# A graph network on one core: layer 0's weights alone made up front, and streams started 26 slots apart

## The chip, the cores and the metric

The kernel runs on one core of one Trainium2 chip. The metric is the device time of one execution in microseconds (us); the time given for a kernel is the median of several executions.

The core has five engines, each with its own instruction queue worked through in order: PE (TensorE, matmuls), DVE (VectorE), ACT (ScalarE), POOL (GpSimd) and SP (SyncE, which issues most transfers). They wait for one another by semaphores. An instruction that waits holds up everything behind it on its engine.

## What is computed

128 graphs of 128 nodes with 128 features pass two blocks, each with a norm ahead and a residual around it. Cut to what matters:

```python
h = maximum(layernorm(x), 0)
for l in range(5):                       # first block, gated graph network
    m   = h @ weight[l]
    agg = einsum('bij,bid->bjd', adj != 0, m)
    h   = gru_cell(agg, h, w_ih, w_hh, b_ih, b_hh)
x = x + h * nodemask[..., None]
h = maximum(layernorm(x), 0)
agg = epsilon * h + adj @ h              # second block
h = silu(rmsnorm(agg @ W1 + b1) * rms_weight)
return x + h @ W2 + b2
```

## The kernel before

**Tiling.** Four graphs form a group (GRAPHS); its state is one 128x512 tile, features on partitions. There are 32 groups. Float32 values are kept as two float16 halves (`..._parts`, HI and LO), so that a product takes three float16 matmuls: HI with HI, LO with HI, HI with LO. `weight[l]` and `w_ih` are multiplied once at the start into `w_agg[l]`, so that a layer has one aggregation and then the gates.

**Streams.** Three streams (0, 1, 2) work on groups m = 3n + s, with their own PSUM banks `b_g` and `b_a`. The second block ("tail") uses the two shared banks `b_p` and `b_q`. A group's first norm, first node and state tiles are made in `prepare`; its adjacency is made ready for the tail in `begin`.

**The order of the work.** Every engine runs the same loop over slots (`schedule`). A layer has 39 slots (STEP), five layers 195 (SPAN), a phase is 65 (GAP). The tables `AT_LAYER` and `AT_TAIL` say at which slot an engine issues which step; between engines only semaphores count, so the numbers set an order on each engine and nothing else. In phase k (round i = k // 3, stream j = k % 3) group k starts its layers. The three streams stand 65 slots apart:

```python
for age in range(STREAMS):
    s, n, at_t = (j - age) % STREAMS, i if age <= j else i - 1, t + GAP * age
```

The tail of group m is issued in phases m+3 and m+4, after its five layers; `prepare` of a group one phase before it starts. Phases 0 to 2 so have no tail, and three streams run only from phase 2 on. At the end phase 32 has two streams, phase 33 one and phase 34 none.

**A layer on PE** (names of the steps in `AT_LAYER`): `hidden_r_hi`, `hidden_r_lo` (old state into gate r), `agg_of_hi`, `agg_of_lo` (eight 128-column matmuls into `b_a`; ACT and DVE make `agg_parts` from it), `input_r` (closes gate r; ACT makes `rgate`), `input_n`, `hidden_n` (DVE then makes `reset_hn`, which frees the bank), `gate_z` (six matmuls). DVE follows with `npre`, z times state, `nmix` and `state`; ACT writes the high half of `state_parts`, POOL the low half (`state_lo`), and SP turns both by DMA transposes into `node_parts` for the next layer.

**A tail**: `back` (PE turns the state back), x1 on DVE, statistics, norm, `sums`, `gram`, `mean_sq`, four chunks (PE) each followed by `normed` (DVE), a sigmoid (ACT), a product (POOL) and two halves, then four projections, `xout` and the store. `back` of the next group waits for all four `normed` of this one, since they share `b_q`.

**Setup.** PE waits for all of w_ih, gru weights, w_hh, W1 and the mask (`w_loaded`), turns them all, and makes five products and W1's Gram matrix. DVE makes everything that follows from them, `w_agg`, `gram`, `w1` and `w2` halves included, before its first `agg_parts`. `xin`, `first_node_parts`, `first_state_parts` and `first_state` exist once and are shared by the streams.

## Time and profile before

| what | value |
|---|---|
| runs | 1089.64, 1090.19, 1093.98 us; median 1090.19 |
| the profiled execution's own time | 1094.51 us |
| its span, first to last instruction | 1092.7 us |
| PE, DVE, ACT, POOL busy | 94%, 88%, 73%, 72% of the span |
| mean granted TensorE clock | 0.97 of full |

The profiled execution is 4.3 us longer than the median of the runs. The matmuls' ends are modelled, so PE busy is not PE at its peak. The granted clock has two levels, 1.00 (2.4 GHz) and 0.50 (1.2 GHz); a value between them is a mean over a stretch.

### The profile page before, as it was taken

To read this page: it belongs to the slowest core of one execution; us is meant where nothing else is said; L and a number is where in the kernel's file an instruction comes from. 1 tells how busy PE (TensorE), PEld (TensorE's weight loads), DVE (VectorE), ACT (ScalarE), POOL (GpSimd) and SP (SyncE) were. 2 spreads that over 40 slices of the span, in tenths; PEclk is the share of its full clock that TensorE was granted. 3 is DMA by queue.
4 is the path that set the end of the run, shared out by engine and by line. 5 is a ranking of instruction groups with operands and counts; after the bars stand their busy time and mean duration, and the time that the engine had idled before them with its cause. 6 is when DMAs were issued, how large, how long until landed. Compare 5 with 4: busy or idle time off the path is not lost.

```text
span 1092.7 us, 21765 instructions
## 1 busy us (share of the span) xinstructions
PE 1022.5 (94%) x7250; PEld 568.1 (52%) x7250; DVE 959.4 (88%) x2074; ACT 797.4 (73%) x1480; POOL 789.4 (72%) x712
## 2 busy tenths in 40 slices
PE   5688999999999999999999999999999999999876
PEld 3134555555555555555555555555555555554433
DVE  5479998999999999999999999999999999997742
ACT  2256787778877878788778787787778777886642
POOL 1234877788787777787787777877877778876664
PEclk9699999999999999999999999999999999999975
DMA  5134343433433433333334433333334333332210
GB/s 127 35 64 87 73 93 79 87 79 87 80 90 81 96 89 78 81 83 78 91 82 91 96 76 87 75 79 86 86 86 96 80 84 77 87 73 54 49 30 20
DMA packets 279032, 86.07 MB, mean 79 GB/s; under 512 B 211024, under 2 KB 278736, under 8 KB 278992
## 3 DMA queue, kind: packets, MB, share of 16 engines
q1 hardware_dynamic: 278992, 85.58, 35.3%
q8 instruction: 20, 0.33, 0.1%
q14 instruction: 20, 0.16, 0.1%
HBM read 26.81 MB, written 8.39 MB: 32 GB/s over the span
## 4 chain that ended last, share of the span: by engine, by line
PE 54%; DVE 28%; issue 7%; ACT 5%; DMA 3%; POOL 2%; DVEq 1%; SPq 0%; POOLq 0%; ACTq 0%
PE b_g L874 30%; DVE reset_hn L727 6%; PE b_a L874 5%; PE b_q L874 5%; DVE nmix L747 4%; DVE normed L803 4%; PE b_a L885 3%; ACT b_g L550 2%; PE b_q L977 2%; PE b_p L1003 2%; DVE ln_stats L688 2%; DMA node_parts<-state_parts 2%; DVE state L753 2%; DVE x L769 2%; DVE b_a L741 2%
## 5 line engine op out<-in xcount | busy, mean ns | idle before, releaser
L874 PE MATMUL b_g<-state_parts,w_state 128*128 128x512 f16 x1152 | 330.9, 382 | 19.8 <-DVE reset_hn L727 14.7
L874 PE MATMUL b_g<-agg_parts,w_agg 128*128 128x512 f16 x960 | 265.0, 384 | 7.9 <-ACT agg_parts L542 4.8
L468 POOL TENSOR_TENSOR active<-normed,sigm 128x512 f32<-128x512 f32 x128 | 163.0, 1274 | 116.9 <-ACT sigm L589 116.9
L442 POOL TENSOR_TENSOR state_parts<-state,state_parts 128x512 f16<-128x512 f32 x160 | 185.7, 1160 | 63.0 <-ACT state_parts L561 62.9
L874 PEld LDWEIGHTS b_g<-state_parts,w_state 128*128 128x128 f16 x1152 | 105.4, 100 | 154.1 <-DVE reset_hn L727 46.5
L561 ACT ACTIVATE state_parts<-state 128x512 f16<-128x512 f32 x160 | 99.8, 624 | 106.5 <-DVE state L753 106.5
L472 POOL TENSOR_TENSOR active_parts<-active,active_parts 128x512 f16<-128x512 f32 x128 | 161.0, 1258 | 14.4 <-ACT active_parts L593 14.4
L874 PEld LDWEIGHTS b_g<-agg_parts,w_agg 128*128 128x128 f16 x960 | 91.4, 98 | 111.0 <-DVE agg_parts L721 16.1
L554 ACT ACTIVATE ncand<-npre,bih_in 128x512 f32<-128x512 f32 x160 | 114.8, 718 | 40.9 <-DVE npre L734 40.7
L874 PE MATMUL b_a<-agg_parts,w_agg 128*128 128x512 f16 x480 | 132.0, 384 | 0.0
L727 DVE SCALAR_TENSOR_TENSOR reset_hn<-b_g,hn_bias,rgate 128x512 f32<-128x512 f32 x160 | 120.0, 750 | 12.7 <-PE b_g L874 10.2
L545 ACT ACTIVATE rgate<-b_g,gate_bias 128x512 f32<-128x512 f32 x160 | 109.8, 686 | 18.0 <-PE b_g L874 16.3
L542 ACT ACTIVATE agg_parts<-b_a 128x512 f16<-128x512 f32 x160 | 93.5, 585 | 32.4 <-PE b_a L885 32.4
L550 ACT ACTIVATE b_g<-b_g,gate_bias 128x512 f32<-128x512 f32 x160 | 104.9, 655 | 16.4 <-PE b_g L874 13.1
L803 DVE SCALAR_TENSOR_TENSOR normed<-b_q,b_scaled,rms_rows 128x512 f32<-128x512 f32 x128 | 95.5, 746 | 23.3 <-PE b_q L874 15.9
L721 DVE TENSOR_TENSOR agg_parts<-b_a,agg_parts 128x512 f16<-128x512 f32 x160 | 108.5, 678 | 8.2 <-ACT agg_parts L542 8.2
L1003 PE MATMUL b_p<-w,active_parts 128*128 128x128 f16 x1536 | 109.8, 222 | 4.9 <-POOL active_parts L472 4.9
L734 DVE TENSOR_TENSOR npre<-b_a,reset_hn 128x512 f32<-128x512 f32 x160 | 109.6, 685 | 4.4
L874 PE MATMUL b_q<-sum_parts,w 128*128 128x512 f16 x384 | 108.2, 392 | 5.1 <-DVE normed L803 3.8
L753 DVE SCALAR_TENSOR_TENSOR state<-nmix,b_a 128x512 f32<-128x512 f32 x160 | 109.3, 683 | 2.5
L747 DVE SCALAR_TENSOR_TENSOR nmix<-b_g,ncand 128x512 f32<-128x512 f32 x160 | 108.9, 681 | 0.0
L741 DVE TENSOR_TENSOR b_a<-b_g,state 128x512 f32<-128x512 f32 x128 | 89.1, 696 | 21.7 <-ACT b_g L550 21.2
(114 smaller groups left out, 1682.4 us busy)
## 6 DMA issues: line engine op xcount, KB each, us to landing
xin<-in_x_dram SPq DMA_DIRECT2D x32, 256.0 KB, 3.0
adj_in<-in_adj_dram SPq DMA_DIRECT2D x32, 256.0 KB, 3.0
xres<-in_x_dram SPq DMA_DIRECT2D x32, 256.0 KB, 3.2
out_dram<-xout SPq DMA_DIRECT2D x32, 256.0 KB, 3.2
node_parts<-state_parts SPq DMA_TRANSPOSE x256, 2.4
w_in<-in_L_gnn_W_dram SPq DMA_DIRECT2D x2, 256.0 KB, 4.6
first_state_parts<-first_node_parts SPq DMA_TRANSPOSE x32, 3.5
adjT_parts<-adj_parts SPq DMA_TRANSPOSE x32, 3.1
```

The costliest lines, as they stand in the source:

```text
L442: pool.tensor_tensor(state_parts[s][:, LO, :], state[s][:, :], state_parts[s][:, HI, :], ALU.subtract).then_inc(h_lo[s], 1)
L468: pool.tensor_tensor(active[c][:, :], normed[c][:, :], sigm[c][:, :], ALU.mult)\
L472: pool.tensor_tensor(active_parts[c][:, LO, :], active[c][:, :], active_parts[c][:, HI, :], ALU.subtract).then_inc(active_lo, 1)
L550: act.activation(zgate[s][:, :], b_g[s][:, :], ACT.Sigmoid, bias=gate_bias[:, UPD:UPD + 1], scale=1.0 / GATE_SCALE).then_inc(z_ready[s], 1)
L554: act.activation(ncand[s][:, :], npre[s][:, :], ACT.Tanh, bias=bih_in[:, NEW:NEW + 1], scale=1.0 / GATE_SCALE).then_inc(n_ready[s], 1)
L727: dve.scalar_tensor_tensor(out=reset_hn[s][:, :], in0=b_g[s][:, :], scalar=hn_bias[:, 0:1], in1=rgate[s][:, :], op0=ALU.add, op1=ALU.mult)\
L741: dve.tensor_tensor(zstate[s][:, :], zgate[s][:, :], old[:, :], ALU.mult)\
L747: dve.scalar_tensor_tensor(out=nmix[s][:, :], in0=zgate[s][:, :], scalar=-1.0, in1=ncand[s][:, :], op0=ALU.add, op1=ALU.mult).then_inc(nmi ...
L753: dve.scalar_tensor_tensor(out=state[s][:, :], in0=nmix[s][:, :], scalar=-STATE_SCALE, in1=zstate[s][:, :], op0=ALU.mult, op1=ALU.add)\
L803: dve.scalar_tensor_tensor(out=normed[c][:, :], in0=b_q[:, :], scalar=b1_scaled[:, c:c + 1], in1=rms_rows[:, :], op0=ALU.add, op1=ALU.mult)\
L874: ins = pe.matmul(out[:, :], w[:, wp, g * P:(g + 1) * P], parts[:, ap, :], start=(first and k == 0), stop=(last and k == len(which) - 1))
L1003: ins = pe.matmul(b_p[:, g * P:(g + 1) * P], active_parts[c][:, part, g * P:(g + 1) * P], w2[:, wp, c, :], start=(c == 0 and part == HI an ...
```

## The change

1. **Setup.** x of group 0 is loaded first. Only w_hh, w_ih and the gru weights are turned ahead, only the product of layer 0 is made (layer 1's follows at once), and the first state of group 0 comes from PE transposes instead of a DMA transpose. The products and halves of layers 1 to 4 lie in phase 0, the mask, W1's transposes and the Gram matrix in phase 1, the halves of W1 and W2 in phase 2. Their multiplication with `rms_w_rows` goes from DVE to POOL, their high halves from DVE to ACT. The five small column loads go from SP's queue to ACT's.
2. **Streams.** They start LAG = 26 slots apart. A stream's round is still 195 slots long, and tails and `begin` stay where they were (phases of 65 slots). `prepare` now runs two phases ahead; group 1's is issued five slots at a time at the start of phase 0 (HASTE), beside group 2's.
3. **Buffers.** `xin`, `first_node_parts`, `first_state_parts` and `first_state` get one copy for each stream, and a fifth layer's halves go to `final_parts`, so that a tail may read them while the stream is in its next group.
4. **Tables.** Nearly all numbers of `AT_LAYER` and `AT_TAIL` are new.

The diff, cut to its core (of the tables two lines):

```diff
 STREAMS = 3
 STEP = 39
+LAG = 26
+HASTE = 5
...
-    hidden_r_hi=3, hidden_r_lo=13, agg_of_hi=8, agg_of_lo=9, input_r=15, input_n=16, hidden_n=19, gate_z=25,
+    hidden_r_hi=7, hidden_r_lo=9, agg_of_hi=12, agg_of_lo=12, input_r=17, input_n=20, hidden_n=21, gate_z=29,
...
-                nxt = (j + 1) % STREAMS, i + (j + 1) // STREAMS
+                ahead = (j + 2) % STREAMS, i + (j + 2) // STREAMS
...
-                    for age in range(STREAMS):
-                        s, n, at_t = (j - age) % STREAMS, i if age <= j else i - 1, t + GAP * age
+                    for s in range(STREAMS):
+                        at_t = GAP * j + t - LAG * s
+                        n = i if at_t >= 0 else i - 1
                         if exists(s, n):
-                            layer(s, n, at_t // STEP, at_t % STEP)
+                            layer(s, n, at_t % SPAN // STEP, at_t % STEP)
...
-                    if exists(*nxt):
-                        prepare(*nxt, t)
+                    if isinstance(i, int) and i == 0 and j == 0:
+                        for q in range(HASTE * t, min(HASTE * t + HASTE, GAP)):
+                            prepare(1, 0, q)
+                    if exists(*ahead):
+                        prepare(*ahead, t)
...
             act.preload_act_table_set("sigmoid_and_others")
+            with nc.allow_non_contiguous_dma(reason="bias columns of a few hundred numbers, once"):
+                act.dma_start(bih_in[:, :], b_ih.rearrange("(g p) -> p g", p=P)).then_inc(bias_loaded, 16)
+                act.dma_start(bhh_in[:, :], b_hh.rearrange("(g p) -> p g", p=P)).then_inc(bias_loaded, 16)
...
                 if at_layer(q, "state_hi"):
-                    if l == 0 and not (isinstance(n, int) and n == 0):
+                    new = state_parts[s] if l < LAYERS - 1 else final_parts[s]
+                    if l == LAYERS - 1 and not is_first(n, 0):
...
                     act.wait_ge(h_ready[s], k)
-                    act.activation(state_parts[s][:, HI, :], state[s][:, :], ACT.Copy).then_inc(h_hi[s], 1)
+                    act.activation(new[:, HI, :], state[s][:, :], ACT.Copy).then_inc(h_hi[s], 1)
...
             def setup():
                 pe.wait_ge(consts_ready, 1)
-                pe.wait_ge(w_loaded, 16 * 5)
+                pe.wait_ge(w_hh_loaded, 16)
                 for g in range(3):
-                    pe.transpose(b_g[0][:, g * P:(g + 1) * P], w_ih_in[:, g, :], ident[:, :])
+                    ins = pe.transpose(b_g[1][:, g * P:(g + 1) * P], w_hh_in[:, g, :], ident[:, :])
+                ins.then_inc(w_hh_turned, 1)
...
+                for g in range(GRAPHS):
+                    pe.wait_ge(norm_ready[0], g + 1)
+                    ins = pe.transpose(b_a[0][:, g * P:(g + 1) * P], ln_out[0][:, g, :], ident[:, :])
+                ins.then_inc(x_turned, 1)
+                pe.wait_ge(w_ih_copied, 1)
+                pe.wait_ge(gru_copied, 2)
+                product(0)
+                pe.wait_ge(w_state_ready, 1)
```

Three places of the order. First DVE from the end of its setup to the first `reset_hn` (names end in the stream's number; for `w_agg` in the layer's). Before:

```order
L714 TENSOR_SCALAR edges1<-adj_in1 128x512
L714 TENSOR_SCALAR edges2<-adj_in2 128x512
L677 TENSOR_TENSOR w1_rms<-w1_in,rms_w_rows 128x512
L631 TENSOR_SCALAR w1<-w1_rms 128x512
L627 SCALAR_TENSOR_TENSOR w1<-w1_rms,w1 128x512
L631 TENSOR_SCALAR w2<-w2_in 128x512
L627 SCALAR_TENSOR_TENSOR w2<-w2_in,w2 128x512
L721 TENSOR_TENSOR agg_parts0<-b_a0,agg_parts0 128x512
L688 BN_STATS ln_stats0<-xin 128x6 x4
L727 SCALAR_TENSOR_TENSOR reset_hn0<-b_g0,hn_bias,rgate0 128x512
```

and now:

```order
L712 TENSOR_SCALAR hn_bias<-bhh_in 128x1
L724 BN_STATS ln_stats0<-xin1 128x6 x4
L730 BN_AGGR ln_mean_var0<-ln_stats0 128x2 x4
L738 TENSOR_SCALAR ln_out0<-xin1,ln_mean_var0,ln_rstd0 128x128 x4
L750 TENSOR_SCALAR edges1<-adj_in1 128x512
L743 SCALAR_TENSOR_TENSOR first_node_parts1<-ln_out0,first_node_parts1 128x512
L757 TENSOR_TENSOR agg_parts0<-b_a0,agg_parts0 128x512
L724 BN_STATS ln_stats0<-xin2 128x6 x4
L750 TENSOR_SCALAR edges2<-adj_in2 128x512
L680 SCALAR_TENSOR_TENSOR w_agg1<-b_q,w_agg1 128x384
L680 SCALAR_TENSOR_TENSOR w_agg2<-b_p,w_agg2 128x384
L763 SCALAR_TENSOR_TENSOR reset_hn0<-b_g0,hn_bias,rgate0 128x512
```

The halves of W1 and W2 are gone from there. Instead group 1's whole norm (`ln_stats0<-xin1` to `first_node_parts1`) stands ahead of stream 0's first `agg_parts0`.

Second PE in the middle of the kernel, around chunks 1 and 2 of a tail (`b_q<-sum_parts,w1`), with stream 0 at its `input_n`. Before:

```order
L874 MATMUL b_a0<-agg_parts0,w_agg4 128x512 x3
L874 MATMUL b_q<-sum_parts,w1 128x512 x3
L874 MATMUL b_g0<-state_parts0,w_state 128x512 x3
L885 MATMUL b_a2<-edges2,node_parts2 128x128 x8
L874 MATMUL b_q<-sum_parts,w1 128x512 x3
L874 MATMUL b_g0<-state_parts0,w_state 128x512 x3
L874 MATMUL b_g0<-agg_parts0,w_agg4 128x512 x3
L874 MATMUL b_g2<-state_parts2,w_state 128x512
L874 MATMUL b_g2<-agg_parts2,w_agg1 128x512 x3
L874 MATMUL b_a2<-agg_parts2,w_agg1 128x512 x3
```

and now:

```order
L942 MATMUL b_a0<-agg_parts0,w_agg4 128x512 x3
L942 MATMUL b_g2<-state_parts2,w_state 128x512 x2
L942 MATMUL b_g0<-state_parts0,w_state 128x512 x3
L942 MATMUL b_g2<-state_parts2,w_state 128x512
L953 MATMUL b_a2<-edges2,node_parts2 128x128 x8
L942 MATMUL b_q<-sum_parts,w1 128x512 x3
L942 MATMUL b_g0<-state_parts0,w_state 128x512 x3
L942 MATMUL b_g0<-agg_parts0,w_agg4 128x512 x3
L942 MATMUL b_q<-sum_parts,w1 128x512 x3
L942 MATMUL b_g2<-agg_parts2,w_agg3 128x512 x3
```

The single matmul of `hidden_r_lo` (`b_g2<-state_parts2`, without x3) has moved from behind `gate_z` to between `hidden_n` and the aggregation. The first chunk shown moved behind the aggregation, so that only the six matmuls of `gate_z` lie between it and the next.

Third PE in the last but one tail (group 30), from group 29's last projections to its first chunk. Before:

```order
L874 MATMUL b_g1<-state_parts1,w_state 128x512 x3
L1003 MATMUL b_p<-w2,active_parts1 128x128 x12
L1003 MATMUL b_p<-w2,active_parts2 128x128 x12
L874 MATMUL b_g1<-state_parts1,w_state 128x512 x3
L874 MATMUL b_g1<-agg_parts1,w_agg3 128x512 x3
L1003 MATMUL b_p<-w2,active_parts3 128x128 x12
L960 MATMUL b_q<-adjT_parts0,ln1_parts 128x128 x12
L874 MATMUL b_g1<-state_parts1,w_state 128x512 x2
L969 MATMUL b_p<-sum_parts,gram 128x512 x2
L971 MATMUL b_p<-sum_parts,gram 128x512
L885 MATMUL b_a1<-edges1,node_parts1 128x128 x8
```

and now:

```order
L942 MATMUL b_g1<-state_parts1,w_state 128x512 x3
L1082 MATMUL b_p<-w2,active_parts1 128x128 x12
L1082 MATMUL b_p<-w2,active_parts2 128x128 x12
L942 MATMUL b_g1<-state_parts1,w_state 128x512 x3
L942 MATMUL b_g1<-agg_parts1,w_agg4 128x512 x3
L1082 MATMUL b_p<-w2,active_parts3 128x128 x12
L1035 MATMUL b_q<-adjT_parts0,ln1_parts 128x128 x12
L1044 MATMUL b_p<-sum_parts,gram 128x512 x2
L1046 MATMUL b_p<-sum_parts,gram 128x512
L1052 MATMUL b_q<-ones,gram_prod 128x1 x4
L942 MATMUL b_q<-sum_parts,w1 128x512 x3
```

Before, stream 1 has more than a whole layer left here, and the tail's steps are laced with it; now its last hidden and gate matmuls stand at the head, and tail steps alone follow.

## Rows read from the trace of the kernel before

**Rows 1.** The page: PE's busy time, and its clock in 40 slices of the span

```profile
PE 1022.5 (94%) x7250; PEld 568.1 (52%) x7250; DVE 959.4 (88%) x2074; ACT 797.4 (73%) x1480; POOL 789.4 (72%) x712
...
PEclk9699999999999999999999999999999999999975
```

**Rows 2.** Busy time by stretches (from:to, us, busy us of each engine, PEclk, DMA share, GB/s)

```profile
27.00:47.00 20.00, 12.61 (x33) 3.61 (x33) 7.18 (x21) 5.25 (x9) 3.47 (x3) 0.51 0.18 41
75.00:101.00 26.00, 23.46 (x141) 11.57 (x140) 23.56 (x47) 17.61 (x29) 10.29 (x9) 1.00 0.42 82
301.80:549.80 248.00, 244.78 (x1802) 137.73 (x1801) 236.61 (x513) 197.00 (x369) 197.23 (x177) 1.00 0.38 85
1061.00:1089.00 28.00, 18.77 (x107) 11.07 (x104) 6.49 (x16) 9.60 (x19) 16.45 (x16) 0.53 0.03 10
...
180.00:185.00 5.00, 5.00 (x20) 2.47 (x19) 3.60 (x9) 2.12 (x4) 0.48 (x1) 0.70 0.40 112
...
985.00:995.00 10.00, 8.82 (x46) 4.63 (x45) 5.72 (x11) 4.79 (x8) 2.75 (x4) 0.83 0.22 52
```

**Rows 3.** Timeline of DVE: the x1 steps of groups 27 to 31

```profile
940.85 1.13 DVE L769 SCALAR_TENSOR_TENSOR x<-b_q,maskT,xres 128x128 f32<-128x128 f32 x4
971.71 1.13 DVE L769 SCALAR_TENSOR_TENSOR x<-b_q,maskT,xres 128x128 f32<-128x128 f32 x4
1004.99 1.13 DVE L769 SCALAR_TENSOR_TENSOR x<-b_q,maskT,xres 128x128 f32<-128x128 f32 x4
1032.29 1.13 DVE L769 SCALAR_TENSOR_TENSOR x<-b_q,maskT,xres 128x128 f32<-128x128 f32 x4 [0.93 <-PE b_q L948]
1059.65 0.61 DVE L769 SCALAR_TENSOR_TENSOR x<-b_q,maskT,xres 128x128 f32<-128x128 f32 x2 [2.02 <-PE b_q L948]
```

**Rows 4.** Timeline: stream 0's first and fifth state, a gate_z of phase 2

```profile
36.07 0.69 DVE L753 SCALAR_TENSOR_TENSOR state<-nmix,b_a 128x512 f32<-128x512 f32 x1
...
87.33 0.82 PE L874 MATMUL b_g<-state_parts,w_state 128*128 128x512 f16 x3 [0.48 <-DVE reset_hn L727]
...
96.12 0.69 DVE L753 SCALAR_TENSOR_TENSOR state<-nmix,b_a 128x512 f32<-128x512 f32 x1
```

**Rows 5.** Timeline of all engines, start to the first reset_hn

```profile
7.26 0.87 PE L842 MATMUL b_g<-ident,w_ih_in 128*128 128x128 f32 x3 [7.26 <-DMA mask_in<-in_nodemask_dram]
...
8.04 0.87 DVE L688 BATCH_NORM_STATS2 ln_stats<-xin 128x6 f32<-128x128 f32 x4 [6.30 <-DMA xin<-in_x_dram]
...
12.16 1.03 POOL L425 TENSOR_TENSOR ln_rstd<-ln_var,minus_half 128x4 f32<-128x4 f32 x1 [10.68 <-ACT ln_var L524]
...
13.30 1.12 DVE L702 TENSOR_SCALAR ln_out<-xin,ln_mean_var,ln_rstd 128x128 f32<-128x128 f32 x4 [0.34 <-POOL ln_rstd L425]
...
20.11 0.56 DVE L627 SCALAR_TENSOR_TENSOR w_agg<-b_g,w_agg 128x384 f16<-128x384 f32 x1 [0.49 <-ACT w_agg L518]
...
21.99 0.59 PE L874 MATMUL b_g<-first_state_parts,w_state 128*128 128x512 f16 x2
...
26.41 0.68 DVE L721 TENSOR_TENSOR agg_parts<-b_a,agg_parts 128x512 f16<-128x512 f32 x1
...
27.80 0.69 ACT L545 ACTIVATE rgate<-b_g,gate_bias 128x512 f32<-128x512 f32 x1 [4.14 <-PE b_g L874]
...
30.47 0.75 DVE L727 SCALAR_TENSOR_TENSOR reset_hn<-b_g,hn_bias,rgate 128x512 f32<-128x512 f32 x1 [2.60 <-PE b_g L874]
```

**Rows 6.** DMA issues from 0 to 30 us: count, KB each, median us to landing

```profile
adj_in<-in_adj_dram SPq DMA_DIRECT2D x3, 256.0 KB, 5.4
...
xin<-in_x_dram SPq DMA_DIRECT2D x2, 256.0 KB, 3.7
```

**Rows 7.** PE's waits from 382 to 710 us: total, times, longest

```profile
PE b_g L874 <- DVE reset_hn L727: 3.5, 14, 0.3
```

**Rows 8.** Timeline of PE: the last back and the last chunk

```profile
1059.01 0.61 PE L948 MATMUL b_q<-ident,state_parts 128*128 128x128 f16 x8 [3.37 <-POOL state_parts L442]
...
1082.08 1.46 PE L874 MATMUL b_q<-sum_parts,w 128*128 128x512 f16 x3 [0.85 <-DVE normed L803]
```

423 lines of the change are left out of this document (256 added, 167 removed).

## The prediction

> **What bounds the kernel now.** I read the page first: PE is busy for 94% of the span and the granted clock is at full level in nearly all slices [rows 1]. The table by stretches then shows three regimes. From 301.8 to 549.8 us, with three streams and a tail side by side, PE is busy for 244.78 of 248.00 us while DVE has 236.61 [rows 2]: PE is the bound, and about 0.4 us are idle per 31 us. One 65-slot stretch (a phase from here on) takes 30.9 us, the distance of two x1 steps, 940.85 to 971.71 [rows 3]. At the start one stream runs alone: from 27 to 47 us PE is busy for 12.61 of 20 us at a mean clock of 0.51, that is at 1.2 GHz nearly throughout [rows 2]. There the chain of one layer sets the time, not work: the first state of stream 0 comes at 36.07, its fifth at 96.12, so 15.0 us a layer (60.05 over 4), whether one, two or three streams run [rows 4]. At the end, from 1061 to 1089 us, one tail is left and PE is busy for 18.77 of 28 us, again near half clock (0.53) [rows 2].
>
> So the kernel pays for filling and draining. A tail can't start before its group's five layers are done, and phases 0 to 2 have none. What they do not do of the later streams' layers is done at the end, where PE is the bound or one stream is too few.
>
> **The change, part by part.**
>
> *1. Setup before the first layer.* Before, PE waits for the last of five weight loads until 7.26 us, turns all weights, makes all five products and W1's, and starts the first gate at 21.99. DVE does the rest of the setup in front of the first agg_parts, which starts at 26.41, and the first sigmoid starts at 27.80 [rows 5]. After the change x is loaded first and only layer 0's weights are made, but the orders of DVE and ACT put group 1's whole first norm ahead of stream 0's agg_parts. The chain, step by step: x is issued at about 0.7 and lands 3.7 us later [rows 6], at 4.4. Statistics 0.87, their joining 0.4, ACT's spread 0.2 and the weight copy before it, POOL's power 1.03 and the normalising 1.12 [rows 5] bring group 0's ln_out to about 9. Transposes, ACT's three copies of 0.6 each, the low half on DVE and the float32 copy bring the first states and layer 0's weights to about 13. Then statistics, joining, spread, power and normalising of group 1, the same rows again (about 4 us), and ACT's relu and DVE's low half (1.3 us) stand before agg_parts: it starts at about 18.4 instead of 26.41, a gain of 8.0. Between agg_parts and reset_hn DVE now has statistics (0.87), edges (0.42) and two weight halves (0.55 each), 1.5 us more than before; these fit in, because reset_hn starts 4.06 us after agg_parts and waits for PE meanwhile [rows 5]. Bounds for this part: 5 us, if the loads land as late as the adjacency loads did (5.4 us, [rows 6]) and one more wait of a POOL step follows, and 10 us.
>
> A rule speaks against one piece of this. The five small column loads move to ACT's queue and now leave beside the first x and weights. Before, they were issued last and no wait was seen for them. The Trainium skill (DMA: Bandwidth & Descriptors, Issuing engines are not separate DMA queues) says that transfers issued by different engines run on the same 16 DMA engines and interleave, and that only issue time is saved; the same page, Rules for kernel authors, adds that a strided last dimension becomes one descriptor per element. By it the first x would land later and the gain be nearer to 6 than 8; no row here shows these loads beside the first ones, and the lower bound above already holds that case.
>
> *2. The first three phases.* Before, they take one chain of 195 slots, 15.0 us a layer. The same chain of stream 0 sets them afterwards, but stream 1 comes in after 26 slots and stream 2 after 52. Their layers are work that PE has room for: in 75 to 101 us with three streams PE is busy for 23.46 of 26.0 us and DVE for 23.56 [rows 2]. DVE gets about 5 us more over the 75 us: four weight halves of 0.56 us [rows 5] and some ten smaller or like steps for the mask, the Gram matrix, W1 and W2. Most of it fits in its 2.4 us of room per 26; I charge 1 us. The clock costs more. At half level a group of three 512-column matmuls takes 1.46 us [rows 8], at full level 0.82 [rows 4], so three streams at half level run at PE's pace and not at the chain's. I charge 2 us. Front in sum: 8.0 - 1 - 2 = 5 us gained, between 0 (three layers at half level, each some 2 us over the pace, beside the lower bound of part 1 in half) and 10.
>
> On the clock the trace shows PE near 1.2 GHz (0.51) from 27 to 47 us, after it had waited for the agg_parts of 26.41 [rows 5], and at 2.4 GHz (1.00) with three streams from 75 to 101 [rows 2]. The Trainium skill (TensorE: Matmul & The Clock Gate, What's actually happening) calls the slow level the default and says that activity releases it; by it, three streams from about 34 us on would lift the clock earlier than before and the charge of 2 us would be a gain of about 1. My sum stays with the charge.
>
> *3. The steady phases.* Streams still stand 13 slots apart within a layer (26 and 52 against 65 and 130, modulo 39), so the order of one layer's steps is almost kept. What moves is hidden_r_lo, from after gate_z to between hidden_n and the aggregation. In the old order gate_z waits for reset_hn: 0.48 us at 87.33 [rows 4] in the first phases, and 3.5 us in 14 places between 382 and 710 [rows 7]. One 512-column matmul (about 0.2 us) now lies inside that wait. The other side: state halves must be ready earlier on POOL, and all tail steps stand elsewhere. All of PE's idle time is 3.22 us in 248 [rows 2], so 27 phases can gain at most 0.4 x 27 = 11 us. A loss has no such limit. I take 2.5 us, a quarter, as only one of several waits is touched and new neighbours may bring others. The new private buffers for first states take away waits that no row shows as ended by them, so I price them at nothing; what covers them is PE's own queue.
>
> *4. The end.* I count in x1 steps [rows 3]. Before: 30.9 us for phase 30, 33.3 for 31, 27.3 for 32 (two streams), 27.4 for 33 (one stream), and 33.0 from the last x1 to the end of the span, 151.9 in sum. The 33.3 holds a drop of the clock to 0.83 between 985 and 995 [rows 2]; without it I count 31.0, so 149.7. Now stream 2's last group ends 78 slots earlier and stream 1's 39. Phase 30 lacks a third of a layer (1.4 us): 29.5. Phases 31 and 32 have two streams each: 27.3 twice. Phase 33 has one stream for 26 slots only, then tails alone. How fast a lone tail runs is in [rows 8]: from its back at 1059.01 to its last chunk at 1082.08, plus 1.46, it is 24.5 us before the next back may start; I take 25. Then the same 33.0. Sum 142.1, a gain of 7.6, taken as 7.5, between 4 (tails alone as slow as the one-stream phase, phase 31 at 29) and 10.
>
> **Sum.** 5 + 2.5 + 7.5 = 15 us. The profiled execution took 1094.5 us (span 1092.7), which would give 1079.5. It lies 4.3 us over the median of 1090.2, about what its two drops of the clock (0.70 in 180 to 185, 0.83 in 985 to 995, [rows 2]) cost. I carry the 15 us to the median: **1075 us**.
>
> **The rivals.**
>
> *A. Front and end gain little, because other waits take over.* The front's chain runs on POOL's power steps and on DMA transposes, and the half clock lasts through two or three streams; phase 31 stays at 31. Then the front gives 1, the steady part 0, the end 4: 1085 us or a little more. For it: DVE has little room, and group 1's norm now stands ahead of stream 0. Against it: the setup that leaves the start is 14 us of PE's time between 7.26 and 21.99. Up to 5.5 us of gain, half a percent and about what a measurement of this kernel can tell from no change, it counts as no change.
>
> *B. Slower: chunk 2 waits for normed in every steady phase.* Before, chunk 1 is followed by a hidden gate, the aggregation and then chunk 2. Now only gate_z's six matmuls (1.3 us) lie between them, and DVE must do reset_hn, npre and normed in that time. If DVE is one step late there, 0.7 us, PE idles for that long; 27 phases cost 19 us, and with agg_parts and the next input_r late behind it up to 1.0 us, 27. Against the 12.5 us of front and end this gives 1097 us and up to 1105. It decides from 0.46 us a phase on. For it: DVE is at 95% in the steady stretch. Against it: the old order already has gaps as narrow, and their waits are 0.2 to 0.3 us.
>
> *C. The steady phases lose all their idle time.* If hidden_r_lo fills the wait and nothing else comes, 0.33 us a phase, 9 us instead of 2.5, come back: 1068 us. If the clock also returns to 2.4 GHz as soon as the third stream is in, the front's charge of 2 us becomes a gain of 1: 1065.
>
> *D. The change doesn't do what it says*, since other dependencies (the shared ln_out, the one x1) keep stream 1 until late: the front stays near 0, giving 1080 us. Group 1's preparation is at the very front of DVE's order, so I see little room for it.
>
> **How the numbers follow.** Forecast with its own spread (1069 to 1081) 0.55; C 0.16; D 0.07; A 0.15, of which half lies within half a percent; B 0.07. Faster by over 0.5% (below 1084.7): 0.55 + 0.16 + 0.07 + 0.07 = 0.85. Within: the other half of A and mild forms of B, 0.09. Slower: 0.06. The range reaches to a little beyond C's lower value and through A: 1063 to 1087.
>
> **What would show it.** Right: the first rgate at 19 to 21 us, the fifth state of stream 0 at 88 to 93 instead of 96.12, x1 steps 30.5 to 31 us apart in the middle, fewer waits of PE on reset_hn, two steps of about 27 and one of about 25 at the end. Wrong: waits on normed or POOL state_parts in the steady waits of PE, steps of 31.5 us or more, or a clock row at half level well past 45 us.

## The result

The changed kernel takes 1079.45 us (median of four runs, 1078.08 to 1079.65), beside 1091.05 us for the kernel before (1089.64 to 1093.98). The ratio is 0.9887 [0.9867, 0.9907]: 11.6 us faster. 1075 us were forecast, in a range of 1063 to 1087.

The profiled execution of the changed kernel took 1078.08 us (span 1076.2), 1.4 us below its median; that of the kernel before lies 3.5 us above the median of its own four. So the profiles differ by 16.4 us and the medians by 11.6: 16.4 - 3.5 - 1.4 = 11.5.

Cut at x1 of group 0 and x1 of group 27, the two spans read as follows (x1 is DVE L769 before and L805 now):

| stretch, us | before | now | gain | forecast |
|---|---|---|---|---|
| start to x1 of group 0 | 100.99 | 94.76 | 6.2 | 5 |
| x1 of group 0 to x1 of group 27 | 839.86 | 836.43 | 3.4 | 2.5 |
| x1 of group 27 to the end of the span | 151.85 | 145.01 | 6.8 | 7.5, and 2.3 for the clock |

Both later gains hold a short drop of the clock that only the old profile has (0.70 from 180 to 185 us, 0.83 from 985 to 995, [rows 2]). Run 8 below, which has the old order but for one step and neither drop, shows what they cost: its step around 180 us takes 31.99 us where the old profile has 33.74, and the one around 985 us 31.60 where it has 33.29, so 1.7 us each. Without them the middle gained about 1.7 us and the end about 5.1.

**The page.** PE is still busy for 94% of a shorter span. Its clock is at 9 tenths or more in 38 of 40 slices; the row answers to [rows 1]. The second slice, 27 to 54 us, has a busy digit of 8, before it had 6.

```profile
PE 1013.0 (94%) x7254; PEld 568.1 (53%) x7254; DVE 950.0 (88%) x2072; ACT 796.3 (74%) x1484; POOL 794.6 (74%) x712
...
PE   5898999999999999999999999999999999998856
...
PEclk9999999999999999999999999999999999999965
```

**Busy time by stretches.** The columns are those of [rows 2].

```profile
20.00:27.00 7.00, 6.07 (x21) 2.52 (x21) 5.19 (x18) 2.57 (x5) 3.18 (x3) 0.84 0.47 114
27.00:47.00 20.00, 17.08 (x99) 8.07 (x98) 16.39 (x32) 12.60 (x21) 6.02 (x6) 1.00 0.44 93
180.00:190.00 10.00, 9.45 (x65) 4.77 (x64) 8.99 (x15) 8.86 (x16) 9.00 (x8) 1.00 0.51 105
301.80:549.80 248.00, 246.47 (x1810) 139.20 (x1808) 235.36 (x515) 197.43 (x371) 199.78 (x177) 1.00 0.38 86
```

From 27 to 47 us PE does 99 matmuls in place of 33 (the counts behind its busy time), at a granted clock of 1.00 (2.4 GHz) in place of 0.51. From 301.8 to 549.8 us it is busy for 246.47 of 248 us, before for 244.78: half of its idle time is gone.

**The start**, a timeline of all engines: the loads PE waits for, stream 0's first layer, and its fifth state. It answers to [rows 4, 5].

```profile
5.63 0.87 PE L919 MATMUL b_g<-ident,w_hh_in 128*128 128x128 f32 x3 [5.63 <-DMA w_hh_in<-in_L_gnn_w_hh_dram]
8.92 1.11 PE L928 MATMUL b_a<-ident,gru_in 128*128 128x128 f32 x4 [1.32 <-DMA gru_in<-in_L_gnn_weight_dram]
...
19.30 0.68 DVE L757 TENSOR_TENSOR agg_parts<-b_a,agg_parts 128x512 f16<-128x512 f32 x1
...
20.83 0.69 ACT L584 ACTIVATE rgate<-b_g,gate_bias 128x512 f32<-128x512 f32 x1 [1.68 <-PE b_g L942]
...
27.29 0.69 DVE L789 SCALAR_TENSOR_TENSOR state<-nmix,b_a 128x512 f32<-128x512 f32 x1
...
89.35 0.69 DVE L789 SCALAR_TENSOR_TENSOR state<-nmix,b_a 128x512 f32<-128x512 f32 x1
```

agg_parts is written 7.1 us earlier than before (8.0 were forecast), the first gate comes 7.0 us earlier, the first state 8.8. Four layers later 6.8 us are left: the four now take 62.06 us, before 60.05. The loads landed late. Of the DMA issues from 0 to 30 us (count, KB each, median us to landing) these rows answer to [rows 6]:

```profile
xin<-in_x_dram SPq DMA_DIRECT2D x4, 256.0 KB, 5.0
adj_in<-in_adj_dram SPq DMA_DIRECT2D x3, 256.0 KB, 7.0
...
gru_in<-in_L_gnn_weight_dram SPq DMA_DIRECT2D x1, 320.0 KB, 6.6
```

**The x1 steps**, timeline of DVE, groups 0, 8 to 11 and 27 to 31; it answers to [rows 3]:

```profile
94.76 1.13 DVE L805 SCALAR_TENSOR_TENSOR x<-b_q,maskT,xres 128x128 f32<-128x128 f32 x4 [0.52 <-PE b_q L1023]
...
344.49 1.13 DVE L805 SCALAR_TENSOR_TENSOR x<-b_q,maskT,xres 128x128 f32<-128x128 f32 x4
376.09 1.13 DVE L805 SCALAR_TENSOR_TENSOR x<-b_q,maskT,xres 128x128 f32<-128x128 f32 x4 [0.71 <-PE b_q L1023]
406.56 1.13 DVE L805 SCALAR_TENSOR_TENSOR x<-b_q,maskT,xres 128x128 f32<-128x128 f32 x4
437.02 1.13 DVE L805 SCALAR_TENSOR_TENSOR x<-b_q,maskT,xres 128x128 f32<-128x128 f32 x4
...
931.19 1.12 DVE L805 SCALAR_TENSOR_TENSOR x<-b_q,maskT,xres 128x128 f32<-128x128 f32 x4 [0.61 <-PE b_q L1023]
961.40 1.12 DVE L805 SCALAR_TENSOR_TENSOR x<-b_q,maskT,xres 128x128 f32<-128x128 f32 x4
989.56 1.12 DVE L805 SCALAR_TENSOR_TENSOR x<-b_q,maskT,xres 128x128 f32<-128x128 f32 x4
1016.71 1.13 DVE L805 SCALAR_TENSOR_TENSOR x<-b_q,maskT,xres 128x128 f32<-128x128 f32 x4 [0.93 <-PE b_q L1023]
1043.20 1.13 DVE L805 SCALAR_TENSOR_TENSOR x<-b_q,maskT,xres 128x128 f32<-128x128 f32 x4 [1.21 <-PE b_q L1023]
```

Two steps of 30.47 us and one of 31.60 repeat, 92.5 us a round of three. All three hold 225 matmuls. Before, all three were near 31.0 (93.05 a round). The last steps are 30.2, 28.2, 27.2 and 26.5 us, and 33.0 follow the last x1.

**PE's waits** from 382 to 710 us (total, times, longest) hold a single row where [rows 7] had 3.5 us on reset_hn:

```profile
PE b_q L1023 <- POOL final_parts L466: 1.6, 3, 0.6
```

That is the `back` of stream 0, once a round. The timeline around one of them shows what is late:

```profile
372.47 1.27 POOL L492 TENSOR_TENSOR active<-normed,sigm 128x512 f32<-128x512 f32 x1
...
373.70 1.38 POOL L466 TENSOR_TENSOR final_parts<-state,final_parts 128x512 f16<-128x512 f32 x1
...
375.23 0.61 PE L1023 MATMUL b_q<-ident,final_parts 128*128 128x128 f16 x8 [0.55 <-POOL final_parts L466]
```

The low half of stream 0's fifth state stands on POOL behind a tail's product, and the back of the next tail needs it.

This list leaves out every wait of under 0.15 us, and part of a longer one hides behind the modelled end of the matmul ahead. So I also took the distance from each matmul's start to the next one's, less the shortest distance that the same two steps have in any of these traces; what is over goes to whatever the later matmul waited for last. From group 9 to group 21 this gives 0.57 us in each of the two short steps and 1.71 in the long one. The difference of 1.1 us is the long step: 0.71 in front of `back` (final_parts from POOL), 0.28 more in front of the turned `rms`, 0.13 on a DMA transpose of node_parts, 0.05 on normed. The 0.28 are POOL's own: its power step for `rms` takes 1.04 us in two steps of three and 1.32 in the third. Why it is longer there is not shown.

**The end.** PE's waits from 931 us on (same columns), and a timeline of PE from group 30's back to the last one:

```profile
PE b_q L942 <- DVE normed L839: 8.4, 9, 1.5
PE b_p L1082 <- POOL active_parts L496: 6.2, 7, 2.4
```

```profile
1016.06 0.61 PE L1023 MATMUL b_q<-ident,final_parts 128*128 128x128 f16 x8
...
1035.13 1.46 PE L942 MATMUL b_q<-sum_parts,w 128*128 128x512 f16 x3 [1.48 <-DVE normed L839]
1037.43 1.46 PE L942 MATMUL b_q<-sum_parts,w 128*128 128x512 f16 x3 [0.85 <-DVE normed L839]
1039.74 1.46 PE L942 MATMUL b_q<-sum_parts,w 128*128 128x512 f16 x3 [0.85 <-DVE normed L839]
1041.00 1.48 PE L1082 MATMUL b_p<-w,active_parts 128*128 128x128 f16 x12
1042.28 0.88 PE L1023 MATMUL b_q<-ident,final_parts 128*128 128x128 f16 x8
```

A lone tail waits for normed from DVE ahead of each of its last three chunks (1.48, 0.85 and 0.85 us), and its projections wait for active_parts from POOL.

### The profile page after: what moved, and what is told of

It reads as the page before. It is cut to its first block, busy times and chain, and to the rows that moved or that the text cites. A ratio compares the mean times of both kernels' runs of the same rounds, so it can differ in the third digit from the quotient of the medians.

```text
span 1076.2 us, 21784 instructions
## 1 busy us (share of the span) xinstructions
PE 1013.0 (94%) x7254; PEld 568.1 (53%) x7254; DVE 950.0 (88%) x2072; ACT 796.3 (74%) x1484; POOL 794.6 (74%) x712
## 4 chain that ended last, share of the span: by engine, by line
PE 64%; DVE 8%; ACT 7%; POOL 7%; DMA 6%; issue 6%; SPq 2%; POOLq 0%; ACTq 0%; DVEq 0%
PE b_g L942 34%; PE b_a L942 6%; PE b_p L1082 6%; PE b_q L942 5%; PE b_a L953 5%; DMA first_state_parts<-first_node_parts 3%; PE b_q L1052 2%; DMA node_parts<-state_parts 2%; ACT b_g L589 2%; SPq L368 2%; PE b_q L1035 2%; POOL state_parts L466 2%; POOL final_parts L466 1%; PE b_q L1023 1%; POOL adj_parts L523 1%
## 5 line engine op out<-in xcount | busy, mean ns | idle before, releaser
L942 PE MATMUL b_g<-state_parts,w_state 128*128 128x512 f16 x1152 | 313.6, 380 | 6.6 <-DVE reset_hn L763 6.4
L942 PE MATMUL b_g<-agg_parts,w_agg 128*128 128x512 f16 x960 | 249.3, 380 | 7.4 <-ACT agg_parts L579 7.1
L466 POOL TENSOR_TENSOR state_parts<-state,state_parts 128x512 f16<-128x512 f32 x128 | 148.4, 1159 | 62.3 <-ACT state_parts L601 62.2
L601 ACT ACTIVATE state_parts<-state 128x512 f16<-128x512 f32 x128 | 80.3, 628 | 148.0 <-DVE state L789 148.0
L496 POOL TENSOR_TENSOR active_parts<-active,active_parts 128x512 f16<-128x512 f32 x128 | 148.3, 1159 | 0.8 <-ACT active_parts L633 0.8
L1082 PE MATMUL b_p<-w,active_parts 128*128 128x128 f16 x1536 | 104.5, 222 | 6.2 <-POOL active_parts L496 6.2
L1082 PEld LDWEIGHTS b_p<-w,active_parts 128*128 128x128 f16 x1536 | 94.6, 99 | 23.3 <-POOL active_parts L496 7.4
```

The source lines that it names most:

```text
L466: pool.tensor_tensor(new[:, LO, :], state[s][:, :], new[:, HI, :], ALU.subtract).then_inc(h_lo[s], 1)
L496: pool.tensor_tensor(active_parts[c][:, LO, :], active[c][:, :], active_parts[c][:, HI, :], ALU.subtract).then_inc(active_lo, 1)
L942: ins = pe.matmul(out[:, :], w[:, wp, g * P:(g + 1) * P], parts[:, ap, :], start=(first and k == 0), stop=(last and k == len(which) - 1))
L1082: ins = pe.matmul(b_p[:, g * P:(g + 1) * P], active_parts[c][:, part, g * P:(g + 1) * P], w2[:, wp, c, :], start=(c == 0 and part == HI an ...
```

## The experiments

The theory after the result: the front's gain is the deferred products; the middle's gain is the moved `hidden_r_lo`, against small losses of the new order; the end's gain is the streams' early end; the column loads on ACT's queue cost the start about 2 us. This table cuts every run's profile in the three stretches. Medians and ratios are against the kernel before on the same chip (its medians: 1091.96 beside the first four, 1090.57 beside the next four, 1092.06 and 1090.22 beside the last two pairs). The changed kernel was not run again beside them, so a comparison with it goes over the ratios, and the profiles are one for each kernel. All diffs are against the changed kernel if nothing else is said.

| run | median | ratio, 95% interval | x1(0) | middle | end | span |
|---|---|---|---|---|---|---|
| before | 1091.05 | 1 | 100.99 | 839.86 | 151.85 | 1092.7 |
| changed | 1079.45 | 0.9887 [0.9867, 0.9907] | 94.76 | 836.43 | 145.01 | 1076.2 |
| 1 e1_lag65 | 1095.28 | 1.004 [1.0023, 1.0057] | 95.80 | 846.56 | 150.84 | 1093.2 |
| 2 e2_rlo17 | 1091.35 | 0.9992 [0.9979, 1.0005] | 95.57 | 847.73 | 145.60 | 1088.9 |
| 3 e3_haste3 | 1078.14 | 0.9871 [0.9845, 0.9897] | 95.40 | 837.28 | 145.42 | 1078.1 |
| 4 e4_slo37 | 1115.50 | 1.022 [1.0194, 1.0247] | 99.98 | 866.10 | 146.42 | 1112.5 |
| 5 e5_products0 | 1084.80 | 0.9946 [0.993, 0.9963] | 102.30 | 836.80 | 145.40 | 1084.5 |
| 6 e6_cols_sp | 1078.13 | 0.9897 [0.9881, 0.9914] | 92.73 | 837.70 | 145.47 | 1075.9 |
| 7 e7_final37 | 1080.94 | 0.9921 [0.9905, 0.9938] | 94.08 | 837.55 | 146.57 | 1078.2 |
| 8 e8_before_rlo7 | 1087.41 | 0.9968 [0.995, 0.9986] | 100.26 | 835.62 | 149.92 | 1085.8 |
| 9 e9_last_back | 1078.76 | 0.9882 [0.9858, 0.9906] | 95.02 | 837.67 | 145.01 | 1077.7 |
| 10 e10_back7 | 1087.04 | 0.9958 [0.9941, 0.9976] | 93.67 | 845.93 | 145.60 | 1085.2 |
| 11 e11_old_tables | 1186.60 | 1.0877 [1.0861, 1.0893] | 105.92 | 930.71 | 149.07 | 1185.7 |
| 12 e12_old_tables_sp | 1187.53 | 1.0894 [1.0878, 1.091] | 104.81 | 930.80 | 150.09 | 1185.7 |

**1. Streams 65 slots apart again.**

```diff
-LAG = 26
+LAG = 65
```

> The changed kernel with its streams 65 slots apart again; setup, buffers and tables stay. Theory (the early start of streams 1 and 2 pays at the end only): x1 of group 0 stays near 94.8 us, the middle stays at 30.5 to 31.6 us a phase, and from x1 of group 27 to the end it takes about 150 instead of 145.0 us, so the time is 5 to 7 us over the changed kernel (about 1085). Rival 1 (the early streams keep TensorE's clock up at the start): the clock falls to half between 25 and 45 us and x1 of group 0 comes 2 to 4 us later as well (about 1088). Rival 2 (the gain is all setup and table): within 2 us of the changed kernel.

The run took 1095.28 us, about 16 us more than the changed kernel. The end is 150.84 us, 5.8 more, as with the old distance. The front, though, loses only 1.0 us: with one stream at work x1 of group 0 comes almost as early. Its clock is lower (first row, the stretch 27 to 47 us), yet the chain of one stream hardly feels it. The 10 us in the middle were not expected at this size. PE waits there (second row, 382 to 710 us) for POOL's final_parts in every phase, not once in three:

```profile
27.00:47.00 20.00, 11.29 (x44) 4.28 (x45) 9.73 (x21) 7.01 (x12) 6.74 (x6) 0.75 0.40 79
```

```profile
PE b_q L1023 <- POOL final_parts L466: 3.3, 10, 0.4
```

By the slots, at 65 every stream ends its fifth layer just ahead of its tail's back; at 26 only stream 0 does, and the others have 39 and 78 slots to spare. By the distances of matmul starts (as in the section on the result) a round of three steps takes 94.0 us in place of 92.5, and the 1.5 us are 0.77 in front of `back`, 0.56 in front of the turned `rms`, 0.21 on reset_hn and 0.10 on normed, less 0.13 on a DMA transpose. The second of these comes from POOL: its power step for `rms` takes 1.32 us in every phase here, in the changed kernel in one of three. Two rows for `rms` from 382 to 710 us (shortest, median and longest in ns), the changed kernel's first:

```profile
L486 POOL TENSOR_TENSOR rms<-mean_sq,minus_half x11: 1037/1038/1319, 392.6 to 700.7; 128x4 f32<-128x4 f32 x11
...
L486 POOL TENSOR_TENSOR rms<-mean_sq,minus_half x11: 1317/1318/1321, 394.7 to 708.2; 128x4 f32<-128x4 f32 x11
```

Nine rounds of 1.5 us would be 13; the first two rounds of the changed kernel are longer than its later ones, so that the middle loses 10.

**2. hidden_r_lo back behind gate_z.**

```diff
-    hidden_r_hi=7, hidden_r_lo=9, agg_of_hi=12, agg_of_lo=12, input_r=17, input_n=20, hidden_n=21, gate_z=29,
+    hidden_r_hi=7, hidden_r_lo=17, agg_of_hi=12, agg_of_lo=12, input_r=17, input_n=20, hidden_n=21, gate_z=29,
```

> The changed kernel with hidden_r_lo behind gate_z again (slot 17 instead of 9). Theory (the moved matmul fills PE's wait for reset_hn in the steady phases): PE's waits for reset_hn come back in the middle (3 to 4 us in 328), a phase takes 0.1 to 0.3 us more, the whole 3 to 8 us more. Rival (the middle's gain comes from the places of the tail steps): no such waits, within 1 us of the changed kernel.

All of the gain is lost: 1091.35 us, and 11.3 us of it in the middle. PE's waits on reset_hn are there again, of the size of [rows 7], and some on normed:

```profile
PE b_g L942 <- DVE reset_hn L763: 3.9, 15, 0.5
PE b_q L942 <- DVE normed L839: 0.6, 3, 0.2
```

**3. Group 1's preparation issued three slots at a time.**

```diff
-HASTE = 5
+HASTE = 3
```

> The changed kernel with HASTE=3 instead of 5: the first agg_parts of stream 0 now stands ahead of group 1's normalising and relu. Theory (group 1's norm lies in the chain of the front): the first sigmoid of gate r starts near 18 instead of 20.8 us; stream 1 starts 2 to 3 us later; x1 of group 0 comes 1.5 to 3 us earlier and the whole is as much faster. Rival (after the first layer DVE's queue and the transposes set the pace of the front): the first sigmoid comes earlier, but x1 of group 0 stays within 0.7 us and so does the time.

No difference: 1078.14 us. agg_parts starts at 17.47 instead of 19.30 us, the first gate at 19.75 instead of 20.83, but the first state at 27.36 (27.29), and x1 of group 0 at 95.40. Taking group 1's norm away from ahead of stream 0's agg_parts gained 1.8 us there, and nothing is left of it at the first state. Part of that may be the clock, 0.76 from 20 to 27 us here against 0.84: at 22.56 us the first group of `gate_z` takes 1.46 us, in the changed kernel 0.82. So this run shows no gain from the order; whether one would be left at a full clock it can't say.

**4. POOL's low halves one slot earlier.**

```diff
-    state_lo=38,
+    state_lo=37,
```

> The changed kernel with state_lo at slot 37 instead of 38, so that POOL makes the low half of stream 0's last state ahead of the third silu product. Theory (each third phase is 1.1 us longer since back waits for POOL's final_parts behind that product): PE's wait for final_parts is gone from the middle and every third phase takes 30.5 to 31.0 instead of 31.6 us; 4 to 10 us less in all. Rival (the wait moves to the projection that needs that product): a new wait on active_parts, within 2 us of the changed kernel or slower.

36 us slower from one slot: x1 of group 0 comes 5.2 us later, the middle takes 29.7 us more and the end 1.4. PE's waits from 382 to 710 us:

```profile
PE b_q L942 <- DVE normed L839: 5.9, 10, 1.4
PE b_p L1059 <- POOL rms L486: 4.5, 10, 0.5
PE b_g L942 <- DVE reset_hn L763: 2.5, 4, 0.6
```

POOL works in order: a low half, which waits for ACT, now stands ahead of the tail's `rms` in every phase. rms_rows, the first normed and the chunks behind it come late, and PE waits 12.9 us in 328 where it waited 1.6.

**5. All products ahead of the first layer.** Only the products and halves of layers 1 to 4 go back to where the old setup had them; W1, W2, the mask and the loads stay as changed:

```diff
-    product1=4, product2=7, product3=33, product4=36, turn_w1=23, make_gram=52,
-    w_agg_hi1=2, w_agg_hi2=14, w_agg_hi3=38, w_agg_hi4=44, w1T_copy=41, w1_hi=28, w2_hi=15,
-    w_agg_lo1=19, w_agg_lo2=21, w_agg_lo3=52, w_agg_lo4=64, edges1=7, edges2=16, columns=23,
+    product1=0, product2=0, product3=0, product4=0, turn_w1=23, make_gram=52,
+    w_agg_hi1=0, w_agg_hi2=0, w_agg_hi3=0, w_agg_hi4=0, w1T_copy=41, w1_hi=28, w2_hi=15,
+    w_agg_lo1=0, w_agg_lo2=0, w_agg_lo3=0, w_agg_lo4=0, edges1=7, edges2=16, columns=23,
```

> The changed kernel with the products and halves of layers 1 to 4 back ahead of the first layer (all their slots 0). Theory (the front's gain is the setup that left the start): five steps of about 1.3 us (a product, a copy on ACT, a low half on DVE, one after the other through two banks) stand before the first gate, so x1 of group 0 comes 3 to 6 us later and the whole is as much slower. Rival (the front is set by group 1's and 2's norms and the DVE queue, into which this work fits): x1 of group 0 within 1 us of 94.8.

x1 of group 0 comes at 102.30 us, 7.5 later and even behind the kernel before, while middle and end stay. So the front's gain hangs on the deferred products; what W1's and W2's part, the order of the loads and the PE transposes give by themselves no run shows. The first gate is 4.4 us later (25.23 us) and the first state 6.1. The clock from 20 to 27 us is 0.68 there (0.84 in the changed kernel) and 0.77 from 27 to 47 (1.00), so a part of the 7.5 us may be the lower clock.

**6. The column loads on SP, behind the first adjacency.** The five loads move as they are from ACT's setup:

```diff
             load_adj(0, 0)
+            with nc.allow_non_contiguous_dma(reason="bias columns of a few hundred numbers, once"):
+                sp.dma_start(bih_in[:, :], b_ih.rearrange("(g p) -> p g", p=P)).then_inc(bias_loaded, 16)
...
-                act.dma_start(bih_in[:, :], b_ih.rearrange("(g p) -> p g", p=P)).then_inc(bias_loaded, 16)
```

> The changed kernel with the five column loads back on SP's queue, behind the first adjacency. Theory (one descriptor for each number, on the same 16 DMA engines beside the first loads, delays them): the gru weights, which PE waited for until 8.92 us, land 1 to 2 us earlier, the first states as much, the first sigmoid 0.5 to 1.5 us earlier; the whole 0 to 1.5 us less. Rival (they cost nothing there): gru weights within 0.3 us of before, and x and adjacency of group 1 land later because SP issues them 3 us later.

The gru weights land 4.4 us after their issue instead of 6.6, and PE turns them 2.2 us earlier (a row of the DMA issues from 0 to 30 us, and one of PE's timeline):

```profile
gru_in<-in_L_gnn_weight_dram SPq DMA_DIRECT2D x1, 320.0 KB, 4.4
```

```profile
6.76 1.11 PE L928 MATMUL b_a<-ident,gru_in 128*128 128x128 f32 x4 [0.22 <-DMA gru_in<-in_L_gnn_weight_dram]
```

x of group 0 lands earlier too: its statistics start at 3.50 us instead of 4.26. The first gate starts at 18.67 us. In the profiles of runs 9 and 10, which keep this edit, it starts at 19.26 and 19.06; with ACT's loads it is 20.58 to 20.83 in the changed kernel and runs 1, 2, 4 and 7. That much is repeated. What is left of it at x1 of group 0 is less sure: 92.73, 95.02 and 93.67 us with the edit, 94.76, 95.57 and 94.08 in the changed kernel and runs 2 and 7. The intervals of the whole time, 0.9897 [0.9881, 0.9914] and 0.9887 [0.9867, 0.9907], tell no difference.

**7. Only the fifth layer's low half one slot earlier on POOL**, against the wait of stream 0's back:

```diff
-                if at_layer(q, "state_lo"):
+                if q == (37 if l == LAYERS - 1 else 38):
```

> The changed kernel with the low half of a fifth layer's state alone at POOL's slot 37, all others at 38. The earlier run moved all of them, also past the power step at slot 37, and brought new waits. Theory (back of stream 0 waits for POOL's final_parts, and that can be had alone): every third phase takes 30.9 to 31.2 instead of 31.6 us, the other two stay at 30.47; 3 to 7 us less in all. Rival (the third silu product has no room either): the wait moves to normed or active_parts, every third phase stays at 31.6 or more.

The wait for final_parts is gone, and another of the same size stands in its place: by the distances of matmul starts, 0.7 us a round have gone from `back` and 0.7 have come on reset_hn. The third step stays at 31.8 us, the middle at 837.6. The theory fell.

```profile
PE b_g L942 <- DVE reset_hn L763: 1.9, 3, 0.6
```

**8. The kernel before, with hidden_r_lo alone moved** (the diff is against that kernel):

```diff
-    hidden_r_hi=3, hidden_r_lo=13, agg_of_hi=8, agg_of_lo=9, input_r=15, input_n=16, hidden_n=19, gate_z=25,
+    hidden_r_hi=3, hidden_r_lo=7, agg_of_hi=8, agg_of_lo=9, input_r=15, input_n=16, hidden_n=19, gate_z=25,
```

> The kernel before the change with one number new: hidden_r_lo at slot 7 instead of 13, between hidden_n and the aggregation. Theory (that matmul fills the wait for reset_hn in any of the two kernels): PE's waits for reset_hn in the middle go, a phase takes 30.6 to 30.8 instead of 31.0 us, 6 to 12 us less in all. Rival (the old tail table makes its own waits elsewhere): a phase stays at 31.0 or longer, since POOL's low half is late or chunks wait for normed.

One number gives 3.2 us, between 1.5 and 5.5 by the interval of the ratio, 0.9968 [0.995, 0.9986]. The middle takes 835.62 us, no longer than in the changed kernel, and reset_hn is gone from the list of PE's waits (by the distances of matmul starts 0.9 us a round are left of 2.2, and 0.9 in front of the third `gram` matmul are new):

```profile
PE b_p L971 <- DVE sum_parts L783: 1.4, 7, 0.2
```

So the steady gain can be had without anything else of the change. This run also tests a baseline of the prediction, the old end at a full clock: its last steps are 30.9, 31.6, 27.4 and 27.0 us, and 33.1, which is 149.9 in sum. The prediction had 149.7, with 31.0 for the second step (too short by 0.6) and 27.4 for the last (too long by 0.4).

**9. The last back ahead of the projection before it**, on top of run 6:

```diff
-                if at(q, "back"):
+                if q == (2 if is_first(m, 31) else AT_TAIL["back"]):
```

> Column loads on SP behind the first adjacency (as in the run before that did this alone), and in addition the back of the last group alone (group 31) issued three slots earlier, ahead of group 30's first projection instead of behind it. Question: does the projection that stands ahead of the last back cost the end anything? Theory: the back must wait for the last normed of group 30 in any case, about 0.85 us behind the end of chunk 3, while the projection takes 1.28 us; so only the rest, 0.4 us, can come back: the step from x1 of group 30 to x1 of group 31 falls from 26.5 to about 26.1 us, x1 of group 0 stays near 92.7 and the time is near 1077.7 us. Rival: the whole 1.28 us lie on the path, the step is 25.2 us and the time near 1076.8. Second rival: the projections that are now behind the back come later themselves and hold up the last group's sums; the rest behind the last x1 grows from 33.0 by up to 1 us and nothing is gained.

```profile
1043.77 1.03 PE L1023 MATMUL b_q<-ident,final_parts 128*128 128x128 f16 x8 [0.85 <-DVE normed L839]
```

The row of PE's timeline shows the back waiting for the last normed instead; the step is 26.62 us, in run 6 26.88, in the changed kernel 26.49. So no gain shows; 0.4 us were expected. Most of the projection lay inside a wait that DVE sets. The time, 1078.76 us, does not tell. Its front shows the clock's part: from 20 to 27 us the granted clock is 0.53, and the first state comes 8.2 us behind the first gate.

```profile
20.00:27.00 7.00, 6.08 (x16) 2.28 (x15) 3.48 (x12) 1.83 (x4) 3.13 (x3) 0.53 0.34 88
```

**10. All backs two slots later**, on top of run 6:

```diff
-    back=5, sums=29, gram=33, mean_sq=38, rows=44, chunk0=43, chunk1=52, chunk2=55, chunk3=67,
+    back=7, sums=29, gram=33, mean_sq=38, rows=44, chunk0=43, chunk1=52, chunk2=55, chunk3=67,
...
-    x1=4, stats1=7, seen1=8, moments1=9, sums_lo=29, gram_prod=30,
+    x1=6, stats1=7, seen1=8, moments1=9, sums_lo=29, gram_prod=30,
```

> Column loads on SP behind the first adjacency, and in addition every tail's back on PE at slot 7 instead of 5 (and the x1 step on DVE at slot 6 instead of 4). In the changed kernel the only steady wait of PE, 0.5 us once in three steps, is the back of stream 0 that waits for the low half of final_parts from POOL, and the third x1 step is 31.6 us against 30.46 for the others. Theory: two slots bring a hidden gate of a stream ahead of the back, which fills that wait: the third step falls to about 31.1 us, the round from 92.5 to about 92.0, nine rounds give 4.5 us, and the time is near 1073.5 us. Rival: the third step is long for another reason and PE's waits move elsewhere as in the run where POOL's step was moved; the steps keep their sum of 92.5 us, and the time stays near 1078. Second rival: x1, statistics and norm come later by the gate's 0.6 us and hold up sums and the first chunk: steps above 30.8 and a time of 1085 or more.

8.2 us more in the middle than run 6. final_parts no longer stands in the list of waits, but reset_hn does, and not in one phase of three but in 10 places. The steps are 31.08 and 31.42.

```profile
PE b_g L942 <- DVE reset_hn L763: 4.0, 10, 0.5
```

**11. The old step numbers under the new streams.** Both tables take the numbers of the kernel before, `prepare` and `begin` included, apart from `load_res`, `load_x` and `store` and what is new; hidden_r_lo is 7. Its core:

```diff
-    hidden_r_hi=7, hidden_r_lo=9, agg_of_hi=12, agg_of_lo=12, input_r=17, input_n=20, hidden_n=21, gate_z=29,
+    hidden_r_hi=3, hidden_r_lo=7, agg_of_hi=8, agg_of_lo=9, input_r=15, input_n=16, hidden_n=19, gate_z=25,
...
-    state_lo=38,
+    state_lo=17,
...
-    norm0_in=38, node_lo0=43,
+    norm0_in=39, node_lo0=51,
```

> The changed kernel with the step numbers of the kernel before in both tables (loads and stores of SP and the entries that are new stay as changed), but hidden_r_lo at 7, the place ahead of the aggregation. So it has the short setup, the streams 26 slots apart and the private buffers, and the old order of everything else. In the kernel before with hidden_r_lo at 7 the stretch from x1 of group 0 to x1 of group 27 took 835.6 us, in the changed kernel 836.4; with the changed tables and streams 65 apart it took 846.6. Theory: the new numbers were only needed to fit the new distances, the order of steps of the streams is the same modulo a layer; the old order with one step moved keeps 836 us in the middle, x1 of group 0 comes near 95 and the end takes 145 to 146, so the time is near 1079 us, the same as the changed kernel. Rival: old numbers do not fit streams 26 apart, since a stream's fifth layer and its next first one fall at other places between the tail's steps and POOL's low half of the last state is late there; the middle is 845 us or more as with streams 65 apart and new numbers, and the time 1088 or more. Second rival: the front suffers, since the setup's later products stand at other places between the layers: x1 of group 0 at 98 or later.

1186.6 us, 107 us over the changed kernel. PE's waits from 382 to 710 us:

```profile
PE b_g L942 <- DMA first_state_parts<-first_node_parts: 20.8, 3, 6.9
PE b_p L1046 <- DVE sum_parts L819: 5.7, 9, 1.5
```

Once a round the x1 step is 40.4 us long, and PE stands for 6.9 us in front of a first `hidden_r_hi` until the DMA transpose of the first state has landed. The slots say why: stream 2 starts 52 slots into a round, and its `prepare` runs in that same stretch of 65 slots; with the old numbers DVE writes its first node halves at slot 51, with the new ones at 43. Neither theory nor rival named this. The waits are not all of it: of the 94 us that the middle is longer, 75 are idle time of PE, and 19 are longer busy time for as many matmuls, at a mean granted clock of 0.96 in place of 1.00.

**12. The same, with the column loads on SP.** The edit is that of run 6.

> As the run with the old step numbers and hidden_r_lo at 7, and the small column loads on SP behind the first adjacency. Three profiles with the loads on SP had the first rgate at 18.7, 19.3 and 19.1 us against 20.6 to 20.8 with ACT's, but x1 of group 0 at 92.7, 95.0 and 93.7 against 94.1 to 95.8. Theory: the 1.5 to 2 us of the first rgate are kept where the clock does not fall between 14 and 27 us; x1 of group 0 is 1 us earlier than in the run without this edit, and the time 1 us less, which five rounds may just show. Rival: the earlier loads only lead to a longer wait and a lower clock ahead of the first states, and nothing is gained.

x1 of group 0 is 1.1 us earlier than in run 11 (104.81), the first gate 1.6 us (19.14 against 20.77). The median is 0.9 us higher, inside the intervals. So the run confirms the earlier start and leaves open whether it ever reaches the end of the kernel.

No version here is measurably faster than the changed kernel.

## Why the prediction was right

**The setup** was right in size. Sum of the chain: agg_parts at 18.4 forecast, 19.30 measured; the first gate 20.83, within the 19 to 21 named. The step that was off is "the chain, step by step": x did land as reckoned (statistics start at 4.26 us), but the weights did not. The gru weights took 6.6 us, the product stood behind them, and layer 0's weights were there at 14.1 us instead of about 13; group 1's norm then took 5.1 us where 5.4 were counted. In run 3 agg_parts comes 1.8 us earlier without the last part of that norm ahead of it, and the first state comes no earlier.

The rule that was set against the column loads applies. Run 6 measured it: 2.2 us on the gru weights, 2.2 on the first gate. The Trainium skill (DMA: Bandwidth & Descriptors, Issuing engines are not separate DMA queues) says that transfers of all issuing engines interleave on the same 16 engines; the trace agrees, the loads on ACT's queue delayed those on SP's. By it the gain was to be nearer 6 than 8. The gain of the first gate was 7.0 us with the delay and 9.1 without.

**The first phases.** The charge of 1 us for DVE's and PE's added work was too small by one: stream 0's four layers take 2.0 us longer, at a clock of 1.00 from 27 us on. The charge of 2 us for a clock at half level was wrong. It was read from 27 to 47 us of the old trace (0.51), where PE was busy for 12.6 of 20 us; with PE busy for 17.1 the same stretch is at 1.00. The trace thus goes the way of the Trainium skill (TensorE: Matmul & The Clock Gate, What's actually happening), which says that activity releases the slow level. What remains of it lies earlier and differs between the profiles: with the clock at 1.00 from 20 to 27 us the first state comes 6.0 us behind the first gate (run 7: 20.58 and 26.59), at 0.84 6.5 us (the changed kernel), at 0.53 8.2 us (run 9).

**The steady phases** came out at 3.4 us for 2.5, of which 1.7 are the old profile's drop of the clock near 180 us [rows 2]; 1.7 are left. That the forecast was near is in part luck, since the reasoning "the order of one layer's steps is almost kept" hid more than it told. Moving hidden_r_lo is worth 11.3 us in the new order (run 2) and 4.2 in the profiles of the old one (run 8, 839.86 - 835.62, or 2.5 without the drop), no less than the whole change gave there. Without the move the new order is 7.9 us slower in the middle than the old one (run 2, 847.73 against 839.86). And the distance of 26 slots, the same modulo a layer as 65, is not neutral: in the new order it is worth 10 us (run 1), about half of it because the last states of streams 1 and 2 are ready long before their backs. With the old numbers the middle is 95 us longer than in run 8, which has them with the old distance; run 11 has the new setup and buffers besides, and the largest wait there is for a first state that comes too late. What a layer hands to its neighbours, the tail's back and the next group's first state, does not go modulo a layer.

Rival B, PE waiting for normed, did not come in the changed kernel: no such wait in its steady row. Run 4 has it, 5.9 us in 328, and is slower than the kernel before, but by another way than B named: there normed is late behind POOL's `rms`, and DVE is not one step late by itself. One of the signs that the prediction named for being wrong did show, in one step of three: 31.6 us, with a wait for POOL's low half. Rival C needed 0.33 us a phase from the steady waits; two steps of three are shorter by more, 0.5, but the third is longer by 0.6. Its full clock for the front came. Rival A's phase 31 at 31 us is 28.2, and D's front near 0 is 6.2.

**The end** was the term that was mis-sized. The steps summed to 142.1 by forecast and to 145.0 by measurement: 30.2 for 29.5, 28.2 for 27.3, 27.2 for 27.3, 26.5 for 25, 33.0 for 33. The end with old streams and a full clock was put at 149.7, run 8 has 149.9. So the streams' early end gave 4.9 us, not 7.5 (5.8 against run 1). The largest miss is the lone tail, 26.5 for 25. Its 24.5 us run from a back to the end of the last chunk [rows 8]. The same stretch takes 25.1 us in the changed kernel (1016.06 to 1041.20), with a stream's last gates still laced into its start; then 1.1 us pass before the next back, which stands behind a projection, and x1 follows its back later by 0.3, as that back is at half clock (0.88 us for 0.61). Run 9 shows that of the 1.1 us at most 0.3 can be had by moving the back ahead: there it waits for normed instead. The prediction's "before the next back may start" left that wait out.

**The sum.** 15 us forecast, 11.6 measured. The profiles gained 16.4. Of these 3.4 are the two drops of the clock that only the old profile has, 1.7 in the middle and 1.7 at the end. The three terms are then 6.2, 1.7 and 5.1, which is 13.0: the front gave 1.2 more than forecast, the middle 0.8 less and the end 2.4 less. (Against run 8's end, 149.92, it gave 4.9.) The old profile lies 3.5 us above its median, as much as its two drops cost, and the new one 1.4 below its own, which makes 11.6 of the 13.0. So the mechanism was the one forecast, with an end term about half too large, and a front term that came out near because one charge was too high and another too low.

**What stays open**: why POOL's power step for `rms` takes 1.32 us in some phases and 1.04 in others; whether the earlier first gate of run 6 ever reaches the end of the kernel; and why waits that were moved in runs 7 and 10 came back on reset_hn in the same size or more.

## What to carry to other kernels

Where a hand-written order keeps the bounding engine at 98 or 99%, look first for a single instruction without urgent readers that can fill the one wait in the steady row: here one matmul moved by six slots gave 3.2 us (1.5 to 5.5) with no other edit. Shortening fill and drain pays by itself, but check what each stream hands over at its group's borders, since a shift by a whole period keeps the order inside the period only. And test the neighbours of a good order: one slot on one engine was worth 36 us.

## What the runs showed of the hardware

Five loads of 0.5 to 2 KB each, issued by ACT beside the first big ones, delayed these by about 2 us: the 320 KB of gru weights landed after 6.5 to 7.0 us with them in the way (the changed kernel and runs 1 to 5, 7 and 11) and after 4.4 to 5.0 us without (runs 6, 9, 10 and 12). The granted clock ahead of 27 us is not the same from kernel to kernel where the orders there are alike, 0.77 to 1.00 from 20 to 27 us in runs 1, 2, 4 and 7; the first state comes at 27.67 us at the one end and 26.59 at the other, as much as some of the front's edits are worth. And the same POOL instruction on 128x4 float32 numbers, the power step for `rms`, takes 1.04 us in two phases of three and 1.32 in the third of the changed kernel, and 1.32 in all with streams 65 slots apart (run 1).
